# Convolutional cross-attention: row-tiled scores, mask and maximum in one pass, keys copied ahead

### Which function is being tuned?

```python
# x (64, 32, 128), ctx_1024 (64, 257, 128), mask (64, 1, 1, 257), 16 heads of 8
x = x + L0_xattn(layernorm(x), ctx)          # attention with a softmax over queries
x = x + L0_attn(layernorm(x))                # long convolution
x = x + L0_ffn(layernorm(x))                 # 16 experts
# the part that is changed:
q = split_heads(conv1d_same(layernorm(x), Wq, bq)) * 8 ** -0.5     # 3 taps
k = split_heads(conv1d_same(ctx, Wk, bk))
v = split_heads(conv1d_same(ctx, Wv, bv))
logits = einsum('bhqd,bhkd->bhqk', q, k) + mask * -1e9
weights = softmax(logits, axis=-1)
x = x + einsum('bhqk,bhkd->bhqd', weights, v).merge_heads() @ Wo + bo
# behind it:
x = x + L1_attn(layernorm(x))                # rotary self-attention
x = x + L1_ffn(layernorm(x))                 # switch-head mixture
```

### What does the change do?

The keys of a batch are copied from the big SBUF tile to one of four small ones by a DMA, on the same queue as mask and values. Each group's score product contracts over its own 32 channels only, at row position 0, 32, 64 or 96 of the array; the masked queries shrink from 16 to 4 head copies. Mask and maximum become one instruction for each group, which writes the negated masked scores and their minimum (the negated maximum); ScalarE's exponential scales by -1. The loads of keys and mask wait for the mask pass, those of the values for the products with them, one batch later. GpSimd makes the replicated reciprocals of batch n-3, not n-2, after the masked queries of batch n.

```diff
-        qbd = sb("qbd", [PT, 2, NH, L])
+        keys = sb("keys", [PT, 4, S])
+        qbd = sb("qbd", [PT, 2, HG, L])
...
-                            wait_count(sp, pv_done, n - 3)
-                            sp.dma_start(v[:, j, :], st.v_dram[n]).then_inc(load_done[j], 16)
-                            sp.dma_start(vl[:, j, :], once.vleft_dram[n]).then_inc(load_done[j], 16)
+                            wait_count(sp, masked_done[1], n - 3)
+                            sp.dma_start(keys[:, j, :], st.ctx_all[:, bass.ds(n, 1), 0:S].rearrange("p o s -> p (o s)")
+                                         ).then_inc(keys_in[j], 16)
                             sp.dma_start(mask[:, j, :], once.mask_dram[bass.ds(n, 1), :].broadcast_to([PT, S])
-                                         ).then_inc(load_done[j], 16)
+                                         ).then_inc(keys_in[j], 16)
+                        if live(i, j, VAL):
+                            m, c = n - VAL, (j - VAL) % 4
+                            wait_count(sp, pv_done, m - 3)
+                            sp.dma_start(v[:, c, :], st.v_dram[m]).then_inc(values_in[c], 16)
+                            sp.dma_start(vl[:, c, :], once.vleft_dram[m]).then_inc(values_in[c], 16)
...
-                                qbd[:, j % 2], qT[:, bass.ds(n * L, L)].unsqueeze(1).broadcast_to([PT, NH, L]),
-                                cst["head16"].unsqueeze(2).broadcast_to([PT, NH, L]), ALU.mult).then_inc(qbd_done, 1)
-                        if live(i, j, PV):
-                            m, c = n - PV, (j - PV) % 2
+                                qbd[:, j % 2], qT[:, bass.ds(n * L, L)].unsqueeze(1).broadcast_to([PT, HG, L]),
+                                cst["head4"].unsqueeze(2).broadcast_to([PT, HG, L]), ALU.mult).then_inc(qbd_done, 1)
+                        if live(i, j, REP):
+                            m, c = n - REP, (j - REP) % 2
...
                                 for g in range(HALF * a, HALF * (a + 1)):
+                                    rows = slice(32 * g, 32 * (g + 1))
                                     mm = nc.tensor.matmul(
-                                        psum[:, g, 0:S], qbd[:, j % 2, HG * g:HG * (g + 1), :].rearrange(
-                                            "p h l -> p (h l)"), keys, start=True, stop=True)
+                                        psum[:, g, 0:S], qbd[rows, j % 2].rearrange("p h l -> p (h l)"),
+                                        keys[rows, j, :], start=True, stop=True, tile_position=(32 * g, 0))
...
+                            pe.wait_ge(values_in[(j - PV) % 4], 32 * (i + (j - PV) // 4 + 1))
...
-                                half = slice(HALF * a, HALF * (a + 1))
                                 dve.wait_ge(s_done[a], n + 1)
-                                nc.vector.tensor_tensor(prob[:, j % 2, half], psum[:, half, 0:S], mask[
-                                    :, j, :].unsqueeze(1).broadcast_to([PT, HALF, S]), ALU.add
-                                    ).then_inc(masked_done[a], 1)
-                                dve.wait_ge(masked_done[a], n + 1)
                                 wait_count(dve, exp_done[a], n - 1)
-                                nc.vector.tensor_reduce(ntop[:, j % 2, half], prob[:, j % 2, half], AX_X, ALU.max,
-                                                        negate=True).then_inc(ntop_done[a], 1)
+                                dve.sem_inc(s_seen)
+                                for g in range(HALF * a, HALF * (a + 1)):
+                                    ins = nc.vector.tensor_tensor_reduce(
+                                        prob[:, j % 2, g, :], psum[:, g, 0:S], mask[:, j, :], -1.0, 3.0e38,
+                                        ALU.add, ALU.min, ntop[:, j % 2, g:g + 1])
+                                ins.then_inc(masked_done[a], 1)
...
-                                act.wait_ge(ntop_done[a], n + 1)
+                                act.wait_ge(masked_done[a], n + 1)
                                 for g in range(HALF * a, HALF * (a + 1)):
-                                    ins = nc.scalar.activation(prob[:, j % 2, g, :], prob[:, j % 2, g, :], ACT.Exp,
+                                    ins = nc.scalar.activation(prob[:, j % 2, g, :], prob[:, j % 2, g, :], ACT.Exp, scale=-1.0,
                                                                bias=ntop[:, j % 2, g:g + 1],
```

More of the change, by code:

```diff
@@ L1250, in conv_cross_attention @@
         heads = sb("heads", [PT, TPB * L])
-        load_done = [sem(f"load_done{k}") for k in range(4)]
+        keys_in = [sem(f"keys_in{k}") for k in range(4)]
+        values_in = [sem(f"values_in{k}") for k in range(4)]
         (qbd_done, inv_done, invrep_done, turned_l, plT_kept, pv_done, scale_kept, attn_done, pairs_done, heads_done,
-         o_done, x_done, x_seen) = map(sem, ("qbd_done", "inv_done", "invrep_done", "turned_l", "plT_kept", "pv_done", "scale_kept",
-                       "attn_done", "pairs_done", "heads_done", "o_done", "x_done", "x_seen"))
-        s_done, masked_done, ntop_done, exp_done, turned, pT_kept = (
+         o_done, x_done, x_seen, s_seen) = map(sem, ("qbd_done", "inv_done", "invrep_done", "turned_l", "plT_kept", "pv_done", "scale_kept",
+                       "attn_done", "pairs_done", "heads_done", "o_done", "x_done", "x_seen", "s_seen"))
+        s_done, masked_done, exp_done, turned, pT_kept = (
             [sem(f"{n}{a}") for a in range(2)] for n in (
-                "s_done", "masked_done", "ntop_done", "exp_done", "turned", "pT_kept"))
+                "s_done", "masked_done", "exp_done", "turned", "pT_kept"))
         T_BANK, A_BANK, O_BANK = 4, 6, 7
@@ L1260, in conv_cross_attention @@
         TL, PV, NORM = 1, 2, 3
+        VAL, REP = 1, 3
         steps = lambda eng, step: tile_steps(eng, step, 2, 1)
@@ L1302, in step @@
                         if live(i, j, 0):
-                            pe.wait_ge(load_done[j], 48 * (i + 1))
+                            pe.wait_ge(keys_in[j], 32 * (i + 1))
                             pe.wait_ge(qbd_done, n + 1)
-                            keys = st.ctx_all[:, bass.ds(n, 1), 0:S].rearrange("p o s -> p (o s)")
                             for a in range(2):
@@ L1371, in step @@
                                 if a == 0:
-                                    dve.wait_ge(load_done[j], 48 * (i + 1))
+                                    dve.wait_ge(keys_in[j], 32 * (i + 1))
                                     wait_count(dve, turned_l, n - 1)
-                                half = slice(HALF * a, HALF * (a + 1))
                                 dve.wait_ge(s_done[a], n + 1)
-                                nc.vector.tensor_tensor(prob[:, j % 2, half], psum[:, half, 0:S], mask[
-                                    :, j, :].unsqueeze(1).broadcast_to([PT, HALF, S]), ALU.add
-                                    ).then_inc(masked_done[a], 1)
-                                dve.wait_ge(masked_done[a], n + 1)
                                 wait_count(dve, exp_done[a], n - 1)
-                                nc.vector.tensor_reduce(ntop[:, j % 2, half], prob[:, j % 2, half], AX_X, ALU.max,
-                                                        negate=True).then_inc(ntop_done[a], 1)
+                                dve.sem_inc(s_seen)
[4 more added lines that the diff above has]
+                                ins.then_inc(masked_done[a], 1)
                             if a == 0 and j == 3 and live_tile(i, 1):
```

### What does the profiler show before the change?

One profiled execution on the slowest core, in us unless ns is written; L12 is line 12 of the kernel. 1 busy time (PEld: TensorE's weight loads), 2 busy tenths in 40 slices (PEclk: granted clock), 3 DMA queues, 4 the chain that ended last, 5 costly groups with the idle time before them and its releaser, 6 DMA issues. The chain is left out here.

```text
span 1628.3 us, 36589 instructions
## 1 busy us (share of the span) xinstructions
PE 1421.2 (87%) x10404; PEld 1066.8 (66%) x10404; DVE 1176.2 (72%) x2957; ACT 876.4 (54%) x2756; POOL 728.5 (45%) x949
## 2 busy tenths in 40 slices
PE   2899999688799869999999566569999999999998
PEld 1566666477699847777777222256777777777775
DVE  6699999693000148888887677758988988888888
ACT  1466666322233236666665132268776777677765
POOL 0488778202100413333332575216655656566664
PEclk7899999797899989999999755569999999999999
DMA  2222221122444312222221000042000000000000
GB/s 82 69 72 71 71 71 58 36 85 97 130 150 154 104 38 60 58 58 58 58 55 46 0 1 0 20 142 73 3 4 2 2 2 4 2 2 2 4 2 4
DMA packets 102380, 79.41 MB, mean 49 GB/s; under 512 B 9860, under 2 KB 98648, under 8 KB 102168
## 3 DMA queue, kind: packets, MB, share of 16 engines
q1 hardware_dynamic: 81142, 57.36, 12.6%
q10 hardware_dynamic: 19618, 18.00, 3.3%
q0 software_dynamic: 1536, 3.15, 0.7%
HBM read 48.72 MB, written 12.78 MB: 38 GB/s over the span
## 5 line engine op out<-in xcount | busy, mean ns | idle before, releaser
L1911 ACT ACTIVATE f_scaled<-psum,f_gate 128x128 f32<-128x128 f32 x1024 | 279.6, 389 | 63.5 <-DVE f_gate L2030 32.6
L2064 DVE SCALAR_TENSOR_TENSOR f_acc<-psum,f_gate,f_acc 128x128 f32<-128x128 f32 x960 | 259.5, 343 | 33.6 <-PE psum L1811 32.7
L1957 POOL TENSOR_TENSOR consts<-f_scaled 128x512 f32<-128x512 f32 x128 | 166.0, 1297 | 200.6 <-ACT f_scaled L1911 198.6
L1443 ACT ACTIVATE d_prob<-d_prob,d_ntop 128x257 f32<-128x257 f32 x256 | 128.1, 501 | 106.2 <-DVE d_ntop L1381 104.0
L1309 PE MATMUL psum<-ctx_all,d_qbd 128*128 (+1 forms) x512 | 127.6, 393 | 7.2 <-DMA d_mask_rows<-mask_dram 5.8
L1376 DVE TENSOR_TENSOR d_prob<-psum,d_mask_rows 128x514 f32<-128x514 f32 x128 | 88.2, 689 | 48.7 <-PE psum L1309 48.3
L1809 PE MATMUL psum<-f_w_hi,f_xs_lo 128*128 128x512 f32 x256 | 115.7, 452 | 5.3 <-ACT f_scaled L1911 4.8
L1809 PE MATMUL psum<-f_w_hi,f_cT_lo 128*128 128x512 f32 x256 | 114.6, 448 | 1.2 <-DVE f_acc L2064 0.8
L1292 POOL TENSOR_TENSOR d_invrep<-d_inv,consts 128x128 f32<-128x128 f32 x64 | 25.5, 399 | 199.6 <-DVE d_inv L1416 152.8
L1309 PEld LDWEIGHTS psum<-ctx_all,d_qbd 128*128 128x128 f32 x512 | 93.6, 192 | 28.5 <-issue 9.3
L738 PE MATMUL psum<-convw,p_ctxT 128*128 128x128 f32 x768 | 103.3, 287 | 4.6 <-PEq L1007 3.7
(11 more groups left out here) (302 smaller groups left out, 3411.9 us busy)
## 6 DMA issues: line engine op xcount, KB each, us to landing
ctx_all<-a_ctxT ACTq DMA_DIRECT2D x64, 129.5 KB, 2.2
p_ctxT<-ctx_all SPq DMA_DIRECT2D x64, 129.5 KB, 2.0
d_mask_rows<-mask_dram SPq DMA_DIRECT2D x64, 128.5 KB
a_ctx_in<-in_ctx SPq DMA_DIRECT2D x64, 128.0 KB, 2.2
v_dram<-p_v ACTq DMA_DIRECT2D x64, 128.0 KB, 2.3
c_w<-in_L_ffn_W SPq DMA_DIRECT2D x32, 256.0 KB
d_v<-v_dram SPq DMA_DIRECT2D x64, 128.0 KB
wall<-in_L_ffn_v_w SPq DMA_DIRECT2D x4, 512.0 KB, 4.0
```

The lines of the kernel that those rows point to most:

```text
L1443: ins = nc.scalar.activation(prob[:, j % 2, g, :], prob[:, j % 2, g, :], ACT.Exp, bias=ntop[:, j % 2, g:g + 1], accum_out=total[:, j % 2, ...
L1911: a = nc.scalar.activation(scaled[:, (k - VL) % 2, e, :], psum[:, V_BANK + f, FP * (e % 4):FP * (e % 4 + 1)], ACT.Copy, scale=gate[:, (k - ...
L1957: nc.gpsimd.tensor_tensor(half, scaled[:, c, 0:4, :], scaled[:, c, 4:8, :], ALU.add).then_inc(v_half, 1)
L2064: ins = nc.vector.scalar_tensor_tensor(acc[:, e % 4], part, g, acc[:, e % 4], ALU.mult, ALU.add)
```

### How fast was the old version?

| | before |
|---|---|
| median of 3 runs | 1631.4 us (1626.19 to 1632.31) |
| profiled execution: time, span | 1630.0 us, 1628.3 us |
| PE busy in the span | 1421.2 us (87%) |
| DVE busy | 1176.2 us (72%) |
| ACT busy | 876.4 us (54%) |
| POOL busy | 728.5 us (45%) |
| score products of the changed stage, first to last start | 599.9 to 886.9 us |

### Did it help?

Change in run time: -3.1%.

| | before | after |
|---|---|---|
| median of 4 runs | 1631.2 us | 1579.6 us (1575.7 to 1581.0) |
| ratio, 95% interval | | 0.9686 [0.9659, 0.9712] |
| profiled span | 1628.3 us | 1578.2 us |
| score products, first to last start | 287.0 us | 231.0 us (600.8 to 831.8) |
| a batch (63 intervals) | 4.56 us | 3.67 us |

A forecast was written before the change was run, and what follows sets the result against it. The prediction took PE to bound the changed stage, with DVE close behind. Going from 4.56 to 3.6 us a batch over 64 batches saves 61 us, giving 1570 us, 8 times in 10 between 1548 and 1594.

The forecast's parts named there:

- Main cause: In the changed stage: PE bounds it, busy 78.3 of 80 us, and the change shortens its score products.
- The size of the score gain: Score products on PE: 1.97 us becomes about 1.1, or 0.8 if all four overlap; 0.85 to 1.15 us off PE.
- TensorE's remaining work: PE in the changed stage: 4.46 us a batch, less the score gain, leaves 3.3 to 3.6 us a batch.
- The pace: Changed stage: 3.6 us a batch against 4.56, PE setting it, some gain lost to waits between PE, DVE and ACT.
- The fused pass: Mask and maximum on DVE: four passes of 0.415 us, 1.66 us against 2.76; DVE falls to about 2.7 us a batch.
- The risk that the prediction named: Fused DVE instruction streams much slower: at 1.0 us each, about 5.0 us a batch, 28 us more in all, 1660 us.
- that TensorE alone bounds the kernel before: Stage before: PE busy 4.46 of 4.56 us a batch; DVE's 35.6 us wait for scores bounded by the same work.
- Outside the stage: Rest of the kernel: no change counted; the whole forecast saving of 61 us comes from the changed stage.
- the sum: Whole kernel: 64 x (4.56 - 3.6) = 61 us less, giving 1570 us.

### Why was the prediction right, and where it was off?

- **Main cause.** The kernel became faster, 1631.2 to 1579.6 us (ratio 0.9686), mainly because TensorE's score products fell from 1.97 to 0.71 us a batch, and TensorE was the stage's limit. With scores over all 128 rows (and the masked queries that they need) put back into the changed kernel, and all else kept, it took 1617.5 us, 38 us more, with TensorE busy 200 of 200 us. The prediction named this cause and forecast 1570 us, within 1548 to 1594.
- **The size of the score gain.** The prediction took 1.1 us for the new scores, because their four row positions are issued as two pairs, each of which waits for VectorE to leave its banks, and named 0.8 us if all four overlap. They took 0.71 us: in the batch read closely VectorE had left the banks 1.3 us before the scores began, so neither pair had to wait. The factor is 1.97 / 0.71 = 2.8. TensorE's busy time fell by less than these 1.26 us, as an instruction's duration overlaps with its neighbours': from 4.30 us a batch with full-row scores in the changed kernel to 3.42 us, which is 0.88 us, at the low end of the 0.85 to 1.15 us forecast. The Trainium skill, page "TensorE: Matmul & The Clock Gate", section "Part 3: Packing small matmuls — row/col tiling", states 3.07 times for four products of 32 rows and 512 columns; this trace, with 257 columns and a factor of 2.8, agrees roughly.
- **TensorE's remaining work** was put at 3.3 to 3.6 us a batch and measured 3.42. The pace was put at 3.6 and measured 3.67; the 0.25 us between work and pace is in part a wait for VectorE's scaling of the heads (9.5 us in 200, or 0.17 us a batch). That the work came out in the range is partly luck: the prediction started from 4.46 us of busy time a batch, and the same full-row work took 4.30 us once its waits were gone.
- **The fused pass** of mask and maximum was put at 0.415 us each, VectorE at about 2.7 us a batch. It takes 0.422 us, but the starts are 0.35 us apart, and VectorE has 2.53 us. Its worth depends on the rest: with two passes put back the kernel took 1593.4 us, 13.8 more, because VectorE then limits at 3.97 us a batch. With full-row scores it was worth 6.8 us in the stage (270.8 against 277.6 us), but only about 2 us in the whole kernel (1617.1 and 1617.5 us with it, 1619.6 without it, overlapping intervals). The risk that the prediction named, a fused pass of 1.0 us, did not come about.
- **The step that failed: that TensorE alone bounds the kernel before.** The prediction judged the loads by a DMA share of 0.27 and gave their new release no price. But before the change a batch's mask load was issued 1.16 us after the end of the value products of four batches earlier, and in about three of four batches the scores began 3.2 to 3.5 us after that. These 4.4 to 4.7 us have to hold one whole batch of TensorE's work, which needs 4.30 us on average, so the loads were a second limit just over it. With neither row positions nor fused pass, the rest of the change alone gave 1619.6 us, 11 us less than before, and the gaps ahead of the score products (7.0 us in 200) were gone. With all loads of a batch released together after the value products again, in the otherwise changed kernel and with the key copy in front of the mask's load, the time was 1640.1 us, slower than the kernel before. TensorE then waited up to 1.4 us for the mask's load in most batches, a batch took 4.38 us even at full clock against 3.67 us, and the mean granted clock fell as well (0.84 in 760 to 840 us). So the release is not where most of the time was won, but the gain of the other parts depends on it. How much of it the old release would have cost without the key copy in front was not measured.
- **Outside the stage** the prediction had no change. The stage became 56.0 us shorter, near the 61 us forecast, and 5.9 us were lost outside, 4.4 of them in the last stage. So the sum erred by 5 us in the stage and 6 us outside it, both to the same side.

### What carries over to other kernels?

Products that contract over a few channels each belong on separate row positions: four of 32 rows ran in little more than a third of the time here. Before such a gain is counted, follow every load from its release to the first instruction that needs it: a low DMA share (0.27 here) says nothing of a round trip, and small gaps written down as "issue" that end nearly the same time after a load was issued, 3.2 to 3.5 us here, point to waits for that load. A reordering of an in-order engine must ask what the moved instruction itself waits for; here moving VectorE's scaling ahead of the mask pass, meant to save a wait of 9.5 us in 200, cost 42 us.

### What did the runs show of the hardware that was not expected?

- **TensorE's waits came with a lower clock, but not at once.** With the scaling of the heads moved ahead, or with one release for all loads, TensorE had pauses of about a microsecond and more, and the mean granted clock from 760 to 840 us was 0.83 and 0.84, against 1.00 in the changed kernel. With one release, though, pauses of 0.6 to 1.4 us stood from 644 to 714 us at a clock of 1.00, and the stretch from 715 to 730 us then had 0.55. With the two VectorE passes put back, TensorE waited up to 0.8 us for the scaling in every second batch and kept 1.00. What makes the clock fall at one place and not at another is open.
- **A fused pass slowed a stage that it does not touch.** In the last stage (first to last accumulation, one profiled execution of each kernel) the three kernels with two passes took 508.5, 509.0 and 508.9 us, and the five with the fused pass 512.9, 511.4, 514.2, 512.9 and 512.5 us. Two pairs differ in the fused pass alone: 509.0 against 512.9 us and 508.9 against 511.4 us. The same two groups have 58 to 59 against 64 to 65 packets on the second DMA queue for instructions, and TensorE's largest group of "issue" idle time in that stage is 28.1 to 28.3 us against 32.0 to 34.3 us. That the longer instruction stream, two instructions for each of four fused passes, shifts where instructions are fetched fits this; it was not tested.
